# Exchanging the copies of PT and OT on ScalarE in a fused decoder layer

### What does this kernel compute?

```python
attn = softmax(einsum('bqhd,bkhd->bhqk', q, k) * scale)      # 16 heads of 16, k and v masked
out  = einsum('bhqk,bkhd->bqhd', attn, v).reshape(B, S, H) @ Wo + bo
x = layernorm(x + out)
# state space, e = 256 channels, n = 16 states, for each t:
state = state * exp(d_t[..., None] * A) + (d_t * u_t)[..., None] * B_t[:, None, :]
y_t   = einsum('ben,bn->be', state, C_t)
x = layernorm(x + swap((y + D * u) * silu(x)))
x = layernorm(x + (sum of gated gelu(x @ expert_w + expert_b)) @ out_w + out_b)
```

### What was edited?

In the rounds that have both copies, ScalarE's program had the copy of OT (with its wait for the transposes of the context) and then the copy of PT (with its wait for the transposes of the probabilities). The change puts the copy of PT first, except in round 9, which keeps the order. In round 10 only the copy of OT is left. Nothing else is moved.

```diff
                 if r == 13:
                     x2_high(2)
-                if 0 <= second < NT:
+                if r == 9:
                     copy_out(second)
                 if 0 <= first < NT:
                     act.wait_ge(pT_mm, first + 1)
                     if first >= 1:
                         act.wait_ge(av_mm, first)
                     act.copy(PT[:, :, :].rearrange("p (m j) s -> p m (j s)", m=2), psA[0:SC, 0:2, :]).then_inc(pT_ok, 1)
+                if 0 <= second < NT and r != 9:
+                    copy_out(second)
                 if r == 4:
                     copy_sums()
```

### Where does the old version spend its time?

One profiled execution on the slowest core, in us unless ns is written; L12 is line 12 of the kernel. 1 busy time (PEld: TensorE's weight loads), 2 busy tenths in 40 slices (PEclk: granted clock), 3 DMA queues, 4 the chain that ended last, 5 costly groups with the idle time before them and its releaser, 6 DMA issues.

```text
span 254.8 us, 3465 instructions
## 1 busy us (share of the span) xinstructions
PE 216.9 (85%) x1050; PEld 161.5 (63%) x1050; DVE 218.8 (86%) x402; ACT 158.0 (62%) x292; POOL 171.4 (67%) x187
## 2 busy tenths in 40 slices
PE   0897898948778998989979898978797999989992
PEld 0342247824466775768757687867685988878871
DVE  0399999997998999999998999999998599955863
ACT  1645599593786775667646675686677587614530
POOL 3336106998997999976995899785999369423002
PEclk9999769995999999977999999999999999999997
DMA  7991386255265473351514074505070400000001
GB/s 247 386 399 52 100 174 125 84 126 126 78 158 105 70 151 86 96 147 31 146 42 133 0 165 67 100 1 145 22 148 18 123 24 0 21 0 23 22 0 41
DMA packets 21244, 25.37 MB, mean 100 GB/s; under 512 B 1677, under 2 KB 19478, under 8 KB 20968
## 3 DMA queue, kind: packets, MB, share of 16 engines
q1 hardware_dynamic: 20328, 23.98, 35.7%
q10 hardware_dynamic: 898, 1.18, 1.4%
HBM read 23.96 MB, written 1.20 MB: 99 GB/s over the span
## 4 chain that ended last, share of the span: by engine, by line
PE 29%; DVE 19%; issue 5%; ACT 4%; POOL 1%; DVEq 0%; POOLq 0%; ACTq 0%
DVE psS L1054 6%; PE psA L567 3%; PE psA L568 3%; PE psA L574 3%; PE psS L390 3%; DVE prods L1063 3%; PE psS L587 3%; DVE s_wk L1193 3%; PE psA L430 2%; PE psA L565 2%; ACT psS L730 1%; PE psS L615 1%; DVE s_wk L1191 1%; ACT L874 1%; DVE s_x L1103 1%
## 5 line engine op out<-in xcount | busy, mean ns | idle before, releaser
L1340 POOL TENSOR_TENSOR dBu<-Bb,du 128x512 f32<-128x512 f32 x64 | 81.3, 1292 | 14.1 <-DVE psS L1054 14.1
L1054 DVE TENSOR_TENSOR_SCAN psS<-psS,dBu 128x512 f32<-128x512 f32 x64 | 78.0, 1220 | 2.1 <-ACT psS L730 1.8
L730 ACT ACTIVATE psS<-delta,aneg 128x256 f32<-128x256 f32 x128 | 55.2, 470 | 18.9 <-DVE prods L1063 18.7
L1063 DVE TENSOR_TENSOR prods<-psS,Cb 128x512 f32<-128x512 f32 x64 | 43.0, 673 | 0.0
L1350 POOL TENSOR_TENSOR psm<-prods 128x512 f32<-128x512 f32 x31 | 40.3, 1300 | 1.7 <-DVE prods L1063 1.7
L390 PE MATMUL psS<-psm,s_pkC 128*128 128x256 f32 x124 | 33.9, 398 | 3.4 <-POOL psm L1350 3.3
L390 PEld LDWEIGHTS psS<-psm,s_pkC 128*128 128x128 f32 x124 | 23.6, 199 | 8.6 <-POOL psm L1350 4.2
L1315 POOL TENSOR_SCALAR ve<-mv 128x1 f32<-128x1 f32 (+1 forms) x20 | 4.4, 221 | 33.3 <-DVE mv L1085 21.3
L567 PE MATMUL psA<-ew_hi,x2h 128*128 128x512 f32 x60 | 23.8, 397 | 0.0
L568 PE MATMUL psA<-ew_lo,x2h 128*128 128x512 f32 x60 | 23.6, 393 | 0.0
L574 PE MATMUL psA<-ew_hi,x2l 128*128 128x512 f32 x58 | 18.2, 395 | 0.0
(11 more groups left out here) (205 smaller groups left out, 467.3 us busy)
## 6 DMA issues: line engine op xcount, KB each, us to landing
Bb<-bc_rows SPq DMA_DIRECT2D x16, 512.0 KB, 6.7
Cb<-bc_rows SPq DMA_DIRECT2D x16, 512.0 KB, 5.3
prods<-in_ew SPq DMA_DIRECT2D x2, 512.0 KB, 7.9
s_xT<-in_xT SPq DMA_DIRECT2D x1, 1024.0 KB, 10.2
dBu<-in_ew SPq DMA_DIRECT2D x2, 512.0 KB, 11.1
s_x<-in_x SPq DMA_DIRECT2D x1, 1024.0 KB, 13.1
out<-th SPq DMA_DIRECT2D x8, 128.0 KB, 1.7
s_pkC<-in_pkC ACTq DMA_DIRECT2D x1, 577.5 KB, 4.4
```

Source lines behind the costliest of these rows:

```text
L730: ins = act.activation(ring(i)[:, h * S:(h + 1) * S], delta[:, e, b * S:(b + 1) * S], ACT.Exp, scale=aneg[:, n:n + 1])
L1054: dve.tensor_tensor_scan(ring(i), ring(i), dBu[:, s % 2, j * 512:(j + 1) * 512], 0.0, ALU.mult, ALU.add).then_inc(scan_ok, 1)
L1063: dve.tensor_tensor(prods[:, s % 2, j * 512:(j + 1) * 512], ring(i), Cb[:, r % 2, (i % 4) * 512 % TOK:(i % 4) * 512 % TOK + 512], ALU.mult ...
L1340: pool.tensor_tensor(dBu[:, e, cols].rearrange("p (h l) -> p h l", h=2), Bb[:, r % 2, cols].rearrange("p (h l) -> p h l", h=2), du[:, e, b ...
```

### How fast was the old version?

| what | value |
|---|---|
| time, median of 3 (range) | 256.65 us (256.65 to 258.4) |
| profiled execution, its time / its span | 256.65 us / 254.8 us |
| busy: vector engine, TensorE, GpSimd, ScalarE | 86%, 85%, 67%, 62% |
| mean granted TensorE clock | 0.953 |
| value products of one tile (L430), rounds 4 to 6 / round 7 | 2.03 us / 3.35 us |

### What happened to the run time?

The edit cost 0.63% of the run time.

| | before | changed |
|---|---|---|
| median (runs) | 257.94 us (20) | 259.22 us (20) |
| range | 255.92 to 258.66 us | 257.22 to 261.04 us |
| ratio to before, 95% interval | 1 | 1.0063, 1.0038 to 1.0089 |
| profiled execution, time / span | 256.65 / 254.8 us | 258.15 / 256.3 us |
| mean granted TensorE clock there | 0.953 | 0.967 |

What follows compares the result with a forecast made beforehand. The prediction took the vector engine to bound rounds 3 to 8. Delays of 0.9, 0.5 and 0.35 us summed to 1.75, taken as 1.3 us after some absorption, for 257.9 us, range 256.2 to 259.6.

Steps and rivals of the forecast that it cites:

- The forecast time: Whole kernel: 257.9 us, a little slower; within 1% had chance 0.80, slower by over 1% 0.15, faster by over 1% 0.05.
- Which copy is wanted first: TensorE's order behind the copies: product with Wo, needing OT, precedes the next scores; nothing needs PT earlier.
- How late OT comes: ScalarE's copies: OT comes up to 0.9 us later, less what ScalarE had waited for the transposes of OT.
- The terms of the sum: Vector engine's delay behind rounds 3, 4 and 5: 0.9, 0.5 and 0.35 us, in all 1.75 us; rounds 6 to 8 have slack.
- second and third term: Vector engine's delay behind round 4, estimated at 0.5 us, and behind round 5, where a 0.75 us delay leaves 0.35 us.
- some is absorbed where the vector engine idles later: Vector engine after the delays: part of the 1.75 us is absorbed in later idle time, so 1.3 us is taken.
- Round 7: ScalarE waited 1.31 us for the transposes of OT; PT's copy partly fits in front, saving ScalarE about 0.4 us.
- The way to end not slower, low clock that moves: Round 7: low-clock stretches move, value products return from 3.35 to 2.03 us, giving back some 2 us, for 256.0 us.

### Why was the prediction right in direction and nearly in size?

**The main cause.** PT is the copy of the transposed probabilities, OT that of the transposed context. Scans are numbered from 0, four to a round, and times between scans are differences of their starts in the traces. The slowdown, ratio 1.0063 or about 1.6 us, comes from the copy of OT running behind the 1.0 us copy of PT on ScalarE. The product with Wo waits for OT (1.87 us against 0.94 behind round 3), and the next scores and then the vector engine wait behind that. With PT first in rounds 3, 4 and 5 alone the kernel took 259.05 us, ratio 1.0075; with PT first in rounds 6, 7 and 8 alone 257.65 us, ratio 1.001; the kernel before, run beside them, took 258.06 us. TensorE's granted clock was 1.00 in all the traces over the rounds where the delay arises, so the clock is not the cause. With the scores moved ahead of the product with Wo, so that they need no OT, the changed order took 257.26 us, ratio 1.0.

**The forecast time.** The forecast of 257.9 us was 256.65, the median of three runs, and 1.3. Over 20 runs the kernel before took 257.94 us and the changed one 259.22, so the forecast time is 1.3 us too low, nearly all of it because those three runs lay 1.3 us below the median of the twenty. That the two medians of 20 differ by 1.28 us, so close to the 1.3 of the forecast, is chance: single times of the kernel before spread over 2.7 us, and the interval allows 1.0 to 2.3.

**Which copy is wanted first.** The prediction said that nothing needs PT earlier, and that TensorE does the product with Wo, which needs OT, ahead of the scores. That was right, and is the whole matter: moving the scores ahead made PT the copy waited for, and then the order PT, OT was 0.86 us shorter over the 16 scans from round 3 on, instead of 1.78 us longer (one trace of each kernel). TensorE did not run the scores, whose copy PT was done, past the waiting product. The Trainium skill, page "TensorE: Matmul & The Clock Gate", section "Step-by-step: what each phase is for", says that weight loads may be pulled ahead but matmuls stay in program order. The trace agrees, with the scores starting 0.93 us behind the start of the product before and 0.94 us with the change.

**How late OT comes.** The prediction said that OT would come later by up to 0.9 us, less what ScalarE had waited for the transposes of OT. Measured: the start of OT came 0.91 us behind the start of PT (76.07 to 76.98). The 1.01 us of the copy counts as 0.91 because the next begins before it ends. The Trainium skill, page "ScalarE: Activation LUTs", section "What ACT_TABLE_LOAD costs", puts the overlap of back-to-back activations at about 93 ns. The two copies here, with 76.07 + 1.01 - 76.98 = 0.10 us, agree.

**The terms of the sum.** The prediction gave the delay of the vector engine as 0.9, 0.5 and 0.35 us behind rounds 3, 4 and 5, and none behind 6 to 8, in all 1.75. Measured by scan starts, over each whole round: 0.93, 0.45 and 0.40, in all 1.78 over scans 12 to 28. The delays of the scores that lie under the second and third term, 0.5 and 0.75 us, stood in the prediction without a working. Counted from the scan ahead of them (19 and 23), the scores came 0.46 and 0.74 us later, so both were close. Behind round 6 TensorE waited 0.19 us for OT and the vector engine not at all.

**The step that missed: "some is absorbed where the vector engine idles later".** The prediction took 0.45 us off for this and came to 1.3. Nothing was absorbed. In the changed kernel scans 28 to 62 took 108.92 us. With PT first in rounds 6 to 8 alone they took 108.94 us, with the same order of copies and the same full clock there, though the scans came in without the delay (39.20 us over scans 12 to 28 against 40.97). The later waits of the vector engine moved along with it; that they are waits for engines that it itself feeds is my reading, and no run took one of them away. So the forecast difference of 1.3 us was too small by this term. The full 1.78 us is inside the measured interval of 1.0 to 2.3 us, and so is 1.3: the times cannot say which is nearer, the traces can.

**Round 7.** The prediction took ScalarE's wait of 1.31 us there for slack in which PT would partly fit, saving ScalarE about 0.4 us. But most of that wait came with the low clock in that stretch (0.50 of full speed from 113 to 117 us). At the full clock and with OT still first in that round (PT first in rounds 3 to 5 alone) ScalarE waited 0.24 us for the transposes of OT, so there was no 0.4 us to save. In the changed kernel, also at the full clock, it had no idle time ahead of the copies. This made no difference to the vector engine.

**The way to end not slower, low clock that moves.** The stretch of low clock did leave round 7 in the changed kernel's profiled execution, but it gave back 0.22 us over scans 28 to 62 and not 2. The estimate took the longer matmuls (3.35 against 2.03 us, and those behind) at full price. At the full clock scan 30 came 0.19 us sooner (3.55 against 3.74 us from the scan before it) and scan 32, behind round 7, 0.63 us sooner (2.97 against 3.60). But 0.60 us was lost again two scans on (scans 33 to 34: 3.83 against 3.23 us). There one instruction of the vector engine (L1103 before, L1105 in the changed kernel) took 1.57 us against 0.97. No run tells why. Meanwhile a low stretch in round 2 cost 0.96 us. The loss stayed over the 20 runs of each kernel, and the 1.78 us lies where the clock was full in both traces, so moving clocks did not decide it.

### What carries over to other kernels?

When two copies share one engine, put first the one whose reader comes first in the consumer's own order: here a matmul that waited held back those behind it on TensorE, and with them what the vector engine takes from them. Count only that part of the delay that is larger than the slack with which the busiest engine arrives, and compare the starts of one repeated instruction between the traces; two kernels that should agree did so within some 0.02 us by it, where the times of these experiments left about 1 us either way. Do not subtract "absorption later" unless the wait that would absorb it can be named.

### What did the runs show of the hardware?

TensorE's granted clock fell from 2.4 to 1.2 GHz (from 1.00 to 0.50 of full speed) in stretches that differ between executions of kernels with the same program up to there. This is the kernel before, 113 to 117 us (columns: window, its length, busy time of PE, PEld, DVE, ACT, POOL, then clock, DMA share, GB/s):

```profile
113.00:117.00 4.00, 4.00 (x19) 3.80 (x19) 3.88 (x10) 2.03 (x6) 1.00 (x3) 0.50 0.39 99
```

and the changed kernel over the same time, where it stayed full:

```profile
113.00:117.00 4.00, 2.93 (x26) 2.66 (x25) 3.93 (x10) 3.34 (x8) 2.00 (x2) 1.00 0.65 173
```

TensorE shows as fully busy at half the clock with fewer matmuls done (19 against 26). What such a stretch costs depends on where it falls. It was 0.82 us in round 7 (0.19 and 0.63), of which 0.60 was then made good, and 0.96 us in round 2. In the kernel with the scores ahead and PT first it was 2.24 us behind round 8 (granted clock 0.50 from 125 to 129 us), where the scan at the head of round 9 came 5.30 us behind the one before it, against 3.06 in all the others. In the runs of the four experiments that the ratios use, the mean clock ran from 0.944 to 0.978, and the times of one variant spread over 2.7 to 3.4 us, about twice the effect studied. What sets the place of these stretches was not tried.
